# Narrow attention: value sums of 512 queries in every second unit, between pass two and pass one

## The edit

`values` no longer takes a half: it multiplies all 512 queries of a block at once, so 8 matmul instructions with 512 columns stand for 16 with 256 in the trace (each f32 matmul of the program appears as two). It is called once in two units, at odd n, between pass two of n and pass one of n+16; before, a half was called in every unit behind pass one. The start and stop flags of the accumulation and the count of the semaphore `av` follow. The last block's values stand behind the loop.

```diff
-                def values(g, i, half):
-
-                    q = slice(half * T // 2, (half + 1) * T // 2)
+                def values(g, i):
+
                     pe.wait_ge(self.s("exp"), self.at("exp", PAIRS * g + 2 * i + 2))
-                    if i == 0 and half == 0:
+                    if i == 0:
                         pe.wait_ge(self.s("vst"), self.at("vst", g + 1))
...
                     for h in range(HH):
-                        last = nc.tensor.matmul(n_o[32 * h:32 * h + 32, q], vn[g % 4][:, i, h, :],
-                                                self.weights(g, i)[:, h, q], start=(i == 0 and g % 2 == 0 and half == 0),
-                                                stop=(i == TPC - 1 and g % 2 == 1 and half == 1))
-                    if half == 1:
-                        last.then_inc(self.s("av"), 1)
+                        last = nc.tensor.matmul(n_o[32 * h:32 * h + 32], vn[g % 4][:, i, h, :],
+                                                self.weights(g, i)[:, h, :], start=(i == 0 and g % 2 == 0),
+                                                stop=(i == TPC - 1 and g % 2 == 1))
+                    last.then_inc(self.s("av"), 1)
...
                         pass2(n)
+
+                        if n >= 3 and n % 2 == 1:
+                            k = (n - 3) // 2
+                            values(k // TPC, k % TPC)
                         if n + 2 * PAIRS < self.units:
                             pass1(n + 2 * PAIRS)
-                        if n >= 3:
-                            k = (n - 3) // 2
-                            values(k // TPC, k % TPC, (n - 3) % 2)
                         if t in (4, 6) and g >= 3 and g % 2 == 1:
                             project((g - 3) // 2, (t - 4) // 2)
-                for n in range(self.units, self.units + 3):
-                    k = (n - 3) // 2
-                    values(k // TPC, k % TPC, (n - 3) % 2)
+                values(self.ng - 1, TPC - 1)
```

## What the kernel has to compute

```python
# L0_attn_b: two softmaxes of 16 heads
A1 = jnp.einsum('bhqd,bhkd->bhqk', Q1, K1) * scaling
A2 = jnp.einsum('bhqd,bhkd->bhqk', Q2, K2) * scaling
attn = jax.nn.softmax(A1, axis=-1) - lamb * jax.nn.softmax(A2, axis=-1)
out = jnp.einsum('bhqk,bhkd->bhqd', attn, V)
...
# L1_attn_b: one masked softmax of 16 heads
scores = jnp.einsum('bthd,bshd->bhts', q, k) * scale
scores = jnp.where(key_mask, scores, -jnp.inf)
attn = jax.nn.softmax(scores, axis=-1)
out = jnp.einsum('bhts,bshd->bthd', attn, v).reshape(B, T, C)
```

## The kernel as it stood

| what | us |
|---|---|
| time, median of 3 runs | 1887.87 (1881.03 to 1893.49) |
| the profiled execution, its own time | 1890.2 |
| its span | 1888.4 |
| TensorE (PE) busy | 1708.6 (90%) |
| VectorE (DVE) busy | 1243.1 (66%) |
| ScalarE (ACT) busy | 1007.7 (53%) |
| GpSimd (POOL) busy | 743.4 (39%) |
| value matmuls (L1184), first start to last, over both uses | 573.5 to 1579.6 |
| row maxima (L1294), busy | 453.3, x384 |

### Profiler output for the unedited kernel

The page is one execution under the profiler, slowest core; times in us unless marked ns, Lnnn a source line. Parts: engine busy times, 40 slices in busy tenths (PEclk is TensorE's granted clock), DMA queues, the critical chain, the costliest instruction groups (busy, mean ns, idle before and its releaser), DMA issues. The chain is left out here.

```text
span 1888.4 us, 29701 instructions
## 1 busy us (share of the span) xinstructions
PE 1708.6 (90%) x10914; PEld 658.8 (35%) x10914; DVE 1243.1 (66%) x1613; ACT 1007.7 (53%) x1434; POOL 743.4 (39%) x879
## 2 busy tenths in 40 slices
PE   6999999998869899999878889999879987799998
PEld 2343444433322222222224434444322223344443
DVE  5677677764478898988477355565578881555554
ACT  4456655654547677777765522233337775223222
POOL 1577777778231111111012045554520111355554
PEclk9899999999888999999999989999979998899999
DMA  5001001101143311111000011111123110111111
GB/s 236 2 25 25 17 22 25 25 14 32 36 151 111 117 51 57 54 53 54 14 1 0 0 41 34 34 33 40 62 69 102 59 44 14 41 31 31 33 33 33
DMA packets 74506, 87.77 MB, mean 46 GB/s; under 512 B 27432, under 2 KB 50352, under 8 KB 74128
## 3 DMA queue, kind: packets, MB, share of 16 engines
q1 hardware_dynamic: 74384, 86.13, 14.7%
HBM read 64.34 MB, written 21.11 MB: 45 GB/s over the span
## 5 line engine op out<-in xcount | busy, mean ns | idle before, releaser
L1294 DVE TENSOR_REDUCE mx_n<-ps 128x2 f32<-128x1024 f32 x384 | 453.3, 1213 | 58.8 <-PE ps L1156 56.4
L2090 POOL TENSOR_TENSOR arena<-pbuf 128x512 bf16<-128x512 f32 x256 | 290.6, 1136 | 267.2 <-DVE pbuf L2034 267.1
L1976 ACT ACTIVATE pbuf<-ps 128x512 f32<-128x512 f32 x256 | 152.7, 597 | 385.4 <-PE ps L1898 385.3
L802 POOL TENSOR_TENSOR arena<-pbuf 128x512 bf16<-128x512 f32 x256 | 266.3, 1053 | 135.4 <-ACT pbuf L615 135.4
L2034 DVE TENSOR_TENSOR pbuf<-pbuf,ps 128x512 f32<-128x512 f32 x256 | 175.3, 685 | 209.6 <-PE ps L1898 166.7
L1281 ACT ACTIVATE pbuf<-ps 128x1024 f32<-128x1024 f32 x258 | 263.0, 1025 | 86.4 <-PE ps L1168 76.4
L1898 PE MATMUL ps<-arena,moe 128*128 128x512 bf16 (+1 forms) x768 | 291.6, 380 | 0.0
L615 ACT ACTIVATE pbuf<-ps 128x512 f32<-128x512 f32 x256 | 151.7, 597 | 183.6 <-PE ps L499 182.3
L655 DVE TENSOR_REDUCE mx<-ps 128x1 f32<-128x512 f32 x256 | 174.0, 686 | 112.9 <-PE ps L439 111.1
L1156 PE MATMUL ps<-arena 50*128 50x512 bf16 x768 | 155.6, 401 | 21.7 <-DMA arena<-n_k 11.0
L1184 PE MATMUL ps<-pbuf,arena 128*32 128x256 f32 x2064 | 167.7, 398 | 4.3 <-ACT sq L1252 4.1
(11 more groups left out here) (263 smaller groups left out, 2607.1 us busy)
## 6 DMA issues: line engine op xcount, KB each, us to landing
arena<-e_w SPq DMA_DIRECT2D x64, 256.0 KB, 3.2
arena<-n_q SPq DMA_DIRECT2D x96, 96.0 KB
arena<-n_k SPq DMA_DIRECT2D x96, 96.0 KB
std<-a_rec SPq DMA_DIRECT2D x32, 256.0 KB, 3.9
moe<-moe_w SPq DMA_DIRECT2D x1, 6144.0 KB, 23.9
std<-n_rec SPq DMA_DIRECT2D x24, 256.0 KB
n_q<-arena SPq DMA_DIRECT2D x8, 384.0 KB, 2.8
n_k<-arena SPq DMA_DIRECT2D x8, 384.0 KB, 3.1
```

What stands on the lines that cost most here:

```text
L802: nc.gpsimd.tensor_tensor(p_low[n % P_SLOTS], p_all[n % P_SLOTS], parts(p_all[n % P_SLOTS])[:, :, 1], ALU.subtract).then_inc(sem("a_rest"), 1)
L1294: nc.vector.reduce_max(mx_n[:, g % 2, at:at + 2], self.slot("d", n), AX.X).then_inc(self.s("max"), 1)
L2090: nc.gpsimd.tensor_tensor(hid_rest[n % 4], hid[n % 4], parts(hid[n % 4])[:, :, 1], ALU.subtract) \
```

## Forecast, written ahead of the run

A closed chain through the row maximum and three PSUM slots was to bound the kernel: 2.95 against 2.70 us a pair, 44 us more, plus 3 us for ScalarE's copy, giving 1935 us, 1898 to 1962.

## Timing with the edit

| | before | after |
|---|---|---|
| time, median, us | 1887.40 (1881.03 to 1893.49, 4 runs) | 1945.18 (1942.78 to 1946.90, 4 runs) |
| span of the profiled execution, us | 1888.4 | 1943.4 |
| TensorE busy, us | 1708.6 | 1640.8 |
| instructions of TensorE (MATMUL) | 10914 | 9268 |

A forecast was written before the change was run, and what follows sets the result against it.

The forecast's parts named there:

- The chain it named: Odd pass one, row maximum, pass two, values, next odd pass one: 2.95 us a pair against 2.70, 44 us more.
- the wait for the exponents: Pass one's wait for the exponents: now covered by the values, so no longer what closes; no size of its own.
- Pass two before the values: TensorE's pass two, as a term of the chain through the row maximum: put at 0.26 us.
- the release: Step from the row maximum's end to pass two in the chain: estimated at 0.05 us.
- The pace before: Narrow attention (L1168) in the kernel before: 1.35 us a unit, 2.70 us a pair, from 74 units in 100 us.
- The values of 512 queries: TensorE's value matmuls between pass two and odd pass one: 1.00 us instead of 1.14, freeing 0.14 us a pair.
- ScalarE's copy of the sums: ScalarE's copy delays the values a little more at every second group: 3 us.
- The rival: Maximum released early enough, chain doesn't close, TensorE's saving comes through: 1861 us; faster by over 1% given 0.12.
- TensorE's saving: One set of eight value matmuls less in each pair: 0.14 us, 192 times, 27 us if TensorE alone set the pace.

## Afterwards

### Why the prediction was right, and which terms were off

**The cause.** The changed kernel took 1945.2 us against 1887.4 because the undivided value sums, 1.00 us, became part of a closed chain: odd pass one, its row maximum, pass two two units later (which takes the PSUM slot that the maximum frees), values, next odd pass one. TensorE works in order, so the next odd pass one can't start before the values in front of it. Each turn lasts 3.03 us for two units; the order before lets its usual pair go in 2.40 us. The mean pair, with disturbances, rose from 2.79 to 3.07 us. Over the 176 pairs that have such a pass one, 0.28 us makes 49 of the 58 us. Between the first and the last pass two of each use the profiled runs differ by 39 us in the first use (350 to 389) and 14 us in the second (175 to 190), 54 of the 55 us between their spans. The clock is no rival: its mean was 0.966 of full speed in the profiled run after and 0.959 before.

**The link was shown, not only argued.** With maxima of 1.22, 0.95 and 0.42 us (over all 512 keys, 384 and 128) the changed kernel's usual pair was 3.03, 2.76 and 2.23 us: what the maximum loses the pair loses, although VectorE was busy with maxima only 78% of the time. With the shortest maximum in both orders the changed one was the faster, 1860.5 against 1868.7 us. So the wide values in this place don't cost by themselves, but by the chain that they lengthen.

**Forecast of the way and size.** The prediction said slower, 1935 us, 1898 to 1962; measured 1945.2. The chain it named is the one in the trace, and so is its remark that the wait for the exponents would be covered: from 700 to 800 us the page shows no idle time before the changed kernel's pass one.

**The terms that were mis-sized.**
- The chain was put at 2.95 us and is 3.03. Pass two before the values takes 0.32 us, not 0.26, which was the distance from pass two to a pass one; the release takes 0.07 us instead of the 0.05 that was assumed with no row behind it. In 176 pairs that is 14 us.
- The pace before was put at 2.70 us a pair, a mean over 700 to 800 us with all disturbances, and set against a computed chain without any. The undisturbed pair of before is 2.40 us. The sum still came out near, since TensorE stands idle 0.89 us a pair in the new order, and the projections fall into that gap: the 22 pairs with a projection took 3.03 us like the others, where before such a pair took 3.03 against 2.40 when it waited for nothing (median of 15), and more when it waited. So the mean after is only 0.04 us above the undisturbed pair, before it was 0.39. The prediction didn't foresee this, so that part of its accuracy is luck. So is this: the measured chain less its 2.70 gives 0.33 us, 58 us in 176 pairs, where the means over 600 to 880 us, 3.07 and 2.79, give 0.28. Where the chain is short the mean doesn't stay this near to it. With the halves merely moved ahead of pass one the chain was 2.60 us as computed, but the kernel took 1911 us and not the 1873 that a comparison with 2.70 gave: its mean pair was 2.86.
- The values of 512 queries were put at 1.00 us and took 1.00, against 1.14 for two halves apart. The wider instruction isn't what saves the 0.14 us: sixteen matmuls of 256 columns in one piece took the same 1.00 us as eight of 512, so it comes from having the sets together.
- That ScalarE's copy of the sums holds the values back a little more was to cost 3 us; TensorE's waits for it rose from 6.7 to 8.7 us.

**Neither half of the change alone explains it.** The placement alone, with halves, cost 22 us (1911.3 against 1888.8) by the chain through the maximum, 2.60 us. The width alone, behind pass one, cost 21 us (1909.9) by the chain through the exponents, 2.83 us. Together they are 58, more than the sum: the full 1.00 us then stands in the longer of the two chains, 3.03 us.

**The rival.** That the chain doesn't close and TensorE's saving comes through (1861 us) did not happen with the full maximum, and the chain closed at every length that was tried; even with 0.42 us the pair followed it, 2.23 us against TensorE's own 1.98.

The Trainium skill, "Perfetto Trace Analysis", section Optimization Strategies, says that where TensorE idles behind other engines, the engines that block the critical path are to be made faster. The runs agree: leaving out a quarter of each maximum brought 41 of the 58 us back.

### What to carry to other kernels

With a shared ring of buffers between engines, write down the closed chains (fill, read, next fill that needs the slot, and everything that an in-order queue puts between) and sum each one; the longest gives the undisturbed pace, however idle the engines are. Compare an undisturbed chain with the undisturbed pace before, taken from a timeline, and means with means. A block of work that saves time in one piece still has to be charged to every chain that it stands in: here it lengthened one in either place tried, and it paid only when the maximum in that chain was cut to a third.

### What the runs showed of the hardware

- A set of eight f32 value matmuls of 256 columns on four strips of 32 output columns takes 0.57 us to the next start when it stands between other work, but two sets back to back take 1.00 us: the second adds 0.43. So a set between pass matmuls costs 0.14 us more than one behind another set; which part of that is the way in and which the way back, no run separates.
- Eight f32 matmuls of 512 columns, 604 ns each in the mean, take 1.06 us together. By the Trainium skill, "TensorE: Matmul & The Clock Gate", section Why this matters for your kernels, small outputs put at different strips of 32 partitions run at the same time; the trace agrees.
- The granted clock was 1.00, the level of 2.4 GHz, in all three stretches of 100 us from 600 to 900 us in the changed kernel, with TensorE 75% busy and a gap of 0.89 us in each pair; before, at 91 to 95% busy, it was 0.97, 1.00 and 0.98.
